# Moving early work between engines in a gated attention and low-rank expert block on one core

### What does this kernel compute?

```python
xn = layernorm(x)
t = Wt @ ctx; p = Wp @ xn; g = Wg @ ctx
att = sum(p * g, per group of channels)            # 8 groups
y = Wz (per group) @ (att * t)
x1 = x + tanh(g_xattn) * (groupnorm(y) * gn_w + gn_b + ctx)
h = layernorm(x1)
base = h @ W_base.T + b_base
lora = (h @ A_stack, weighted by the top 2 of softmax(h @ W_router.T)) @ B_stack * 2
out = x1 + tanh(g_ffn) * (base + lora)
```

### What was edited?

VectorE no longer forms tile 1 of batch 0's x + tanh(g) * ctx: ScalarE writes tanh(g) * ctx into `fin`, and GpSimd adds it to x. In VectorE's program all y statistics of batch 0 stand ahead of its sums of v * w_g; batch 1's first x1 tile stands ahead of the second residual of batch 0; `xt_low` of batch 1 stands ahead of `xd_low` of batch 2. ScalarE does `hct_high(0, 1)` ahead of `finish(0, 0)`. GpSimd's order of weight halves and reciprocal roots is changed, and `b_up`'s low part is made in two pieces. In every later batch `hct_low` of tile 1 stands between the two tiles of the next batch's x statistics.

```diff
--- before.py
+++ after.py
@@ -234,6 +234,8 @@
         x_rstd_ready = sem("x_rstd_ready")
         x_shift_ready = sem("x_shift_ready")
         w_sum_ready = sem("w_sum_ready")
+        ctx_scaled = sem("ctx_scaled")
+        second_sum_ready = sem("second_sum_ready")
         s_done = sem("s_done")
         s_scaled_ready = sem("s_scaled_ready")
         sn_ready = sem("sn_ready")
@@ -515,24 +517,30 @@
                                     base=0, pattern=[[-1, P]], channel_multiplier=1).then_inc(ident_ready, 1)
             pool.wait_ge(consts_ready, 1)
             rstd_x(0)
+            pool.wait_ge(ctx_scaled, 1)
+            pool.wait_ge(x_shift_ready, T)
+            nc.gpsimd.tensor_tensor(x_first[:, 1, :], x_first[:, 1, :], fin[:, :], ALU.add)\
+                .then_inc(second_sum_ready, 1)
             pool.wait_ge(wm_hi, 1)
             nc.gpsimd.tensor_tensor(w_m[1][:, :, :], w_m_full[:, :, :], w_m[0][:, :, :].bitcast(F32),
                                     ALU.subtract).then_inc(wm_ready, 1)
             rstd_group(0)
             pool.wait_ge(x1_ready, 1)
-            half_low(0, 0)
+            half_low(0, 0, 2)
+            half_low(0, 0, 2, 2)
             half_low(0, 1)
-            half_low(1, 0, 2)
             rstd_x(1)
-            half_low(1, 0, 2, 2)
             rstd_x1(0)
+            half_low(1, 0)
             half_low(1, 1)
             half_low(2, 0)
             half_low(2, 1)
             rstd_group(1)
             pool.wait_ge(up_hi, 1)
-            nc.gpsimd.tensor_tensor(b_up[1][:, :], b_up_raw[:, :], b_up[0][:, :].bitcast(F32), ALU.subtract)\
-                .then_inc(up_split, 1)
+            for h in range(HALVES):
+                at = slice(h * NF, (h + 1) * NF)
+                nc.gpsimd.tensor_tensor(b_up[1][:, at], b_up_raw[:, at], b_up[0][:, at].bitcast(F32), ALU.subtract)\
+                    .then_inc(up_split, 1)
             def step(i, prepare):
                 residual(i - 1)
                 if prepare:
@@ -684,6 +692,9 @@
             act.wait_ge(small_loaded, 16)
             nc.scalar.activation(tg[:, :], gates[:, :], ACT.Tanh).then_inc(tanh_done, 1)
             y_copy(0, 0)
+            act.wait_ge(tanh_done, 1)
+            act.wait_ge(c_sum_ready, T)
+            nc.scalar.activation(fin[:, :], ctx_of(0, 1), ACT.Copy, scale=tg[:, 0:1]).then_inc(ctx_scaled, 1)
             scale_s(0, 0)
             y_copy(0, 1)
             scale_s(0, 1)
@@ -694,6 +705,7 @@
             act.wait_ge(wp_loaded, 16)
             nc.scalar.activation(w_p[0][:, :, :], w_p_raw[:, :, :], ACT.Copy).then_inc(wp_hi, 1)
             half_high(0, 0)
+            act.wait_ge(second_sum_ready, 1)
             for t in range(T):
                 ctx_sum(1, t, fin[:, :])
                 ctx_column(1, t)
@@ -768,8 +780,8 @@
             exps(0, 1)
             context(2)
             x1_center(1, 0)
+            hct_high(0, 1)
             finish(0, 0)
-            hct_high(0, 1)
             xt_high(1, 0)
             xt_high(1, 1)
             x1_center(1, 1)
@@ -828,7 +840,8 @@
                 wait_ctx(dve, b, t)
                 wait_x(dve, b, t)
                 nc.vector.scalar_tensor_tensor(x_of(b)[:, t, :], ctx_of(b, t), tg[:, 0:1], x_of(b)[:, t, :],
-                                               ALU.mult, ALU.add).then_inc(w_sum_ready, 1)
+                                               ALU.mult, ALU.add)\
+                    .then_inc(w_sum_ready, T if is_batch(b, 0) else 1)
 
             def xd_low(b, h):
                 dve.wait_ge(xd_hi_ready, split_count(2, b, h + 1))
@@ -929,8 +942,13 @@
                         dve.wait_ge(c_sum_ready, T)
                     else:
                         dve.wait_ge(x1c_ready, count(T, b, 0))
-                        dve.wait_ge(resid_ready, count(T, b, 0))
-                dve.wait_ge(w_sum_ready, count(T, b, t + 1))
+                        dve.wait_ge(resid_ready, 1 if is_batch(b, 1) else count(T, b, 0))
+                elif is_batch(b, 1):
+                    dve.wait_ge(resid_ready, T)
+                if is_batch(b, 0) and t == 1:
+                    dve.wait_ge(second_sum_ready, 1)
+                else:
+                    dve.wait_ge(w_sum_ready, count(T, b, t + 1))
                 nc.vector.scalar_tensor_tensor(x1[:, t, :], y0[:, t, :], gn_scale[:, t:t + 1],
                                                x_of(b)[:, t, :], ALU.mult, ALU.add).then_inc(x1_ready, 1)
 
@@ -1025,15 +1043,15 @@
             center_s(0, 1)
             y_stat(0, 0)
             y_stat(0, 1)
+            y_stat(0, 2)
+            y_stat(0, 3)
             dve.wait_ge(tanh_done, 1)
             dve.wait_ge(gn_loaded, 16)
             nc.vector.tensor_scalar(gn_tg[:, :, :], gn_wb[:, :, :], tg[:, 0:1], None, ALU.mult)\
                 .then_inc(gn_tg_ready, 1)
-            y_stat(0, 2)
             dve.wait_ge(wg_loaded, 16)
             att_sum(0, 0)
             att_sum(0, 1)
-            y_stat(0, 3)
             y_means(0)
             dve.wait_ge(gn_tg_ready, 1)
             group_means(0)
@@ -1043,7 +1061,6 @@
             x1_sum(0, 0)
             group_shift(0)
             x1_stat(0, 0)
-            sum_inputs(0, 1)
             x1_sum(0, 1)
             x1_stat(0, 1)
             xt_low(0, 0)
@@ -1072,17 +1089,17 @@
             hct_low(0, 0)
             group_var(1)
             gate(0, 1)
-            residual_early(0, 1)
             group_scalars(1)
             x1_sum(1, 0)
             group_shift(1)
             x1_stat(1, 0)
+            residual_early(0, 1)
             x1_sum(1, 1)
             hct_low(0, 1)
             x1_stat(1, 1)
-            xd_low(2, 0)
             xt_low(1, 0)
             xt_low(1, 1)
+            xd_low(2, 0)
             xd_low(2, 1)
             cd_low_early(2, 0)
             cd_low_early(2, 1)
@@ -1106,10 +1123,9 @@
             y_stat(2, 3)
             y_means(2)
 
-            def next_stats(b):
-                for t in range(T):
-                    x_stat(b, t)
-                    x_scalars(b, t)
+            def next_stats(b, t):
+                x_stat(b, t)
+                x_scalars(b, t)
 
             def next_inputs(b):
                 sum_inputs(b, 0)
@@ -1130,9 +1146,10 @@
                 group_scalars(i)
                 new_residual(i)
                 if prepare:
-                    next_stats(i + 1)
+                    next_stats(i + 1, 0)
                 hct_low(i - 1, 1)
                 if prepare:
+                    next_stats(i + 1, 1)
                     next_inputs(i + 1)
 
             def step(i, prepare):
@@ -1328,7 +1345,7 @@
 
             def rest_up(b, t):
                 if t == 0 and is_batch(b, 0):
-                    pe.wait_ge(up_split, 1)
+                    pe.wait_ge(up_split, HALVES)
                 pe.wait_ge(hct_lo_ready, credited(T, b, t + 1))
                 for n in range(len(CHUNKS)):
                     last = up(t, n)
```

### What did one profiled run look like?

One profiled execution on the slowest core, in us unless ns is written; L12 is line 12 of the kernel. 1 busy time (PEld: TensorE's weight loads), 2 busy tenths in 40 slices (PEclk: granted clock), 3 DMA queues, 4 the chain that ended last, 5 costly groups with the idle time before them and its releaser, 6 DMA issues.

```text
span 372.1 us, 6247 instructions
## 1 busy us (share of the span) xinstructions
PE 363.9 (98%) x2146; PEld 344.6 (93%) x2146; DVE 240.9 (65%) x722; ACT 170.2 (46%) x283; POOL 177.3 (48%) x114
## 2 busy tenths in 40 slices
PE   8999899899999999999999999999999999999996
PEld 8676889798998999999999989999999999999996
DVE  1378989799588357875579476793578745553401
ACT  1456986505644566425735258244664251044030
POOL 0017998148714943288414845078241880032510
PEclk9999999899999999999999999999999999999999
DMA  7999913314704290315603173131913110001102
GB/s 253 375 385 385 389 58 113 114 57 151 245 26 147 84 291 22 114 56 160 234 0 123 46 262 133 56 113 56 276 63 112 57 59 0 2 0 56 58 0 113
DMA packets 20866, 48.80 MB, mean 131 GB/s; under 512 B 2160, under 2 KB 6384, under 8 KB 20848
## 3 DMA queue, kind: packets, MB, share of 16 engines
q1 hardware_dynamic: 20528, 48.54, 37.1%
q10 hardware_dynamic: 320, 0.03, 0.1%
HBM read 40.18 MB, written 8.39 MB: 131 GB/s over the span
## 4 chain that ended last, share of the span: by engine, by line
PE 83%; DVE 8%; issue 3%; POOL 2%; ACT 1%; DMA 1%; POOLq 0%; DVEq 0%
PE bank L1182 57%; PE bank L1192 9%; PE bank L1298 5%; PE bank L1268 4%; PE bank L1229 2%; PE bank L1212 2%; DVE x L934 2%; DVE resid L840 1%; DVE x_stats L940 1%; DMA x_w<-in_x 1%; POOL cd_lo L480 1%; PE bank L1353 1%; PE bank L1238 1%; PE bank L1222 0%; DVE x_w L830 0%
## 5 line engine op out<-in xcount | busy, mean ns | idle before, releaser
L1182 PE MATMUL bank<-w_ext_hi,xt_hi 128*128 128x384 f32 (+1 forms) x384 | 132.6, 345 | 0.0
L1182 PE MATMUL bank<-w_ext_lo,xt_hi 128*128 128x384 f32 (+1 forms) x384 | 129.8, 338 | 0.0
L1182 PE MATMUL bank<-w_ext_hi,xt_lo 128*128 128x384 f32 (+1 forms) x384 | 129.7, 338 | 0.0
L1182 PEld LDWEIGHTS bank<-w_ext_hi,xt_hi 128*128 128x128 f32 x384 | 72.8, 190 | 0.8 <-ACT s_scaled L608 0.3
L1182 PEld LDWEIGHTS bank<-w_ext_hi,xt_lo 128*128 128x128 f32 x384 | 72.6, 189 | 0.3
L1182 PEld LDWEIGHTS bank<-w_ext_lo,xt_hi 128*128 128x128 f32 x384 | 72.5, 189 | 0.0
L503 POOL TENSOR_TENSOR fin<-fin,resid 128x1024 f32<-128x1024 f32 x15 | 36.0, 2399 | 28.0 <-ACT fin L652 19.8
L652 ACT ACTIVATE fin<-bank,fin_shift,fin_scale 128x384 f32<-128x384 f32 (+1 forms) x45 | 25.3, 632 | 39.5 <-PE bank L1298 25.4
L480 POOL TENSOR_TENSOR cd_lo<-cd_raw,cd_hi 128x1024 fp32r<-128x1024 f32 x10 | 23.8, 2399 | 28.5 <-ACT cd_hi L596 28.5
L626 ACT ACTIVATE y<-x,x_neg_mean 128x1024 f32<-128x1024 f32 x16 | 18.5, 1154 | 33.5 <-DVE x_var L947 32.8
L497 POOL TENSOR_TENSOR resid<-x,tf_bias 128x1024 f32<-128x1024 f32 x14 | 33.2, 2393 | 0.6
(11 more groups left out here) (140 smaller groups left out, 697.6 us busy)
## 6 DMA issues: line engine op xcount, KB each, us to landing
out<-fin SPq DMA_DIRECT2D x15, 512.0 KB, 2.7
cd_raw<-in_ctx_cols SPq DMA_DIRECT2D x14, 512.0 KB, 7.4
xd_raw<-in_x_cols SPq DMA_DIRECT2D x14, 512.0 KB, 8.2
cs_raw<-in_ctx SPq DMA_DIRECT2D x14, 512.0 KB, 6.0
x_w<-in_x SPq DMA_DIRECT2D x14, 512.0 KB, 3.3
w_ext_raw<-in_w_ext_t SPq DMA_DIRECT2D x4, 768.0 KB, 14.1
w_ext_raw<-in_w_ext_t SPq DMA_DIRECT2D x2, 784.0 KB, 11.6
cd_first<-in_ctx_cols SPq DMA_DIRECT2D x4, 256.0 KB, 4.6
```

Source lines behind the costliest of these rows:

```text
L1182: last = nc.tensor.matmul(dst, w_at(weights[a], k), m_at(moving[c], k), start=(k == 0 and (a, c) == PARTS[0]), stop=(k == steps - 1 and (a ...
```

### How fast was the old version?

| what | value |
|---|---|
| time, median of 3 runs | 372.71 us (372.4 to 373.24) |
| the profiled execution's own time | 373.9 us |
| its span | 372.1 us |
| PE (TensorE matmul) busy | 363.9 us (98%) |
| PEld (weight loads) busy | 344.6 us (93%) |
| DVE (VectorE) busy | 240.9 us (65%) |
| ACT (ScalarE) busy | 170.2 us (46%) |
| POOL (GpSimd) busy | 177.3 us (48%) |

### What did the forecast say?

The prediction took VectorE's chain to bound the kernel: of TensorE's 4.6 us and VectorE's 3.3 us the smaller counts, less some 0.3 us for contention, nothing more from later batches. Forecast 369.7 us, range 368.2 to 371.3.

### Faster or slower?

New time over old: 0.990, so faster.

The kernel after the change took 369.48 us (median of 6 runs, 368.94 to 371.08); the kernel before, timed again beside it, 373.41 us. The ratio is 0.990, with a 95% interval of 0.9884 to 0.9917, which on 373.41 us is 3.1 to 4.3 us less, 3.7 us in the middle. One of the six executions of the kernel before took 380.31 us, in a second, slower state, and the ratio leaves it out.

The account below looks back on a forecast made before the run.

Parts of the forecast that it names:

- VectorE's chain: VectorE works without a gap from 71.1 to 87.9 us, setting batch 2's y products; moves 3.3 us earlier.
- TensorE's own gaps: TensorE's side, first 90 us: 1.3 + 1.4 + 1.6 + 0.3 for small waits, 4.6 us if all came back.
- 0.3 us for contention: Some 0.3 us taken off VectorE's 3.3 us gain for contention.
- the half clock behind the stall: Granted clock 0.84 for 10 us behind TensorE's stall at 71.47 us; 1.6 us that may also come back.
- the smaller sum: Of TensorE's 4.6 us and VectorE's 3.3 us, the smaller counts: 3.3 us.
- moving the second sum of x and gated ctx: Batch 0, tile 1: the 1.28 us sum leaves VectorE, so TensorE's 1.32 us wait before the transposes gives back about 1.3.
- GpSimd's end of splits: GpSimd's weight splits end at 60.6 us, hold the group's reciprocal root until then and bound VectorE's gain.
- the residual stepping aside: VectorE's 3.37 us residual goes behind batch 1's x1; with the wait for ScalarE, hct_low ends 3.3 us earlier.
- the end of the wait for ScalarE: VectorE no longer waits for ScalarE's 1.67 us finish; with the residual, hct_low ends near 68.1 instead of 71.4 us.
- later batches get nothing more: Later batches keep the gain and add none: VectorE has 5.6 us of slack in each.
- the clock could fall behind a longer stall ahead of the y products: TensorE meets a longer single stall near 85 us, the clock drops longer; then about 374 us; slower overall 0.05.

Follow-up runs that it names:

- the three swaps: Kernel before plus hct_high(0, 1) ahead of finish(0, 0), batch 1's first x1 ahead of the second residual, xt_low(1) ahead of xd_low(2): 372.48 us against 373.47.

### Why was the prediction right, and where its steps were not?

The forecast was 369.7 us, in 368.2 to 371.3; measured were 369.48 us, 3.7 us less than before by the ratio of 0.9900 (0.9884 to 0.9917). The main cause is that VectorE's chain lets TensorE begin the y products of batch 2 (its first matmuls on split ctx) 3.39 us sooner, counted from GpSimd's first weight split: 54.05 us instead of 57.44. The forecast had this mechanism and, nearly, this number; of what the number is made up it had two terms wrong. Its steps:

- That TensorE's own gaps (1.3 us ahead of batch 0's second transposes, 1.4 us for the low part of the gate product, 1.6 us of half clock) don't add up to the gain, because VectorE's chain sets when batch 2's y products start: right. In the kernel before they started at 88.03 us, 0.14 us behind VectorE's last low part of ctx; after the change at 83.93 us, 0.10 us behind it, with TensorE standing 1.1 us ahead. The forecast was 3.3 us less 0.3 us for contention.
- That the half clock behind the stall is worth nothing by itself: the forecast left its 1.6 us out of the smaller sum, and rightly by what was measured. With only the gate product's low part moved in the later batches, the kernel had the same stall of 1.41 us and full clock behind it, and started its y products 57.41 us after the first split, against 57.44 us with the half clock.
- That moving the second sum of x and gated ctx only gives back TensorE's wait, and VectorE's chain doesn't gain from it: wrong. With that sum moved alone the y products came 1.01 us sooner and the ratio was 0.9972 (0.9949 to 0.9995). The forecast took GpSimd's end of splits, 60.6 us, as fixed. But while VectorE ran the sum and the x1 tile behind it, two weight splits took 2.0 us each instead of 1.0; without the sum only one did. With the sum alone put back into the changed kernel, the splits lost 0.96 us, GpSimd stood another 1.03 us for batch 1's statistics, and the y products came 2.31 us later.
- That the residual stepping aside and the end of the wait for ScalarE give VectorE 3.3 us: mis-sized. Only the second held. With ScalarE's swap of the gate product's high part alone, the y products came 1.56 us sooner (ratio 0.9956, 0.9931 to 0.9981); with the residual's swap and one more added they came 1.79 us sooner, 0.23 more. Undisturbed the residual takes 1.22 us of its 3.37; the rest was a wait for GpSimd's 2.4 us of `b_up`, which the x1 tile put ahead of it inherited, so that residual and x1 together took 4.39 us instead of 4.65. The low part of `b_up` in two pieces gave 0.37 us more: made whole again in the changed kernel, x1 took 3.23 us instead of 2.11.
- So, added one after another, the 3.39 us are about 1.0 for the sum, 1.8 for the swaps and 0.4 for the two pieces. The shares depend on what else is changed, as the 2.31 us for the sum in the changed kernel show. 0.2 us are left that no run isolates; two runs (the three swaps alone, the sum put back) had a wait of 0.46 us on VectorE ahead of batch 2's first low part of ctx, whose cause is open. Nor does a run isolate the y statistics put first (from VectorE's first x statistics to the first split it took 15.08 us before and 14.85 after, but 14.77 in two kernels that lacked this part) or GpSimd's new order of weight halves and roots; from the first split to batch 1's root the changed kernel took 29.06 us, and the kernel before with only the sum moved 29.00.
- That later batches get nothing more: wrong for one execution. In the kernel before TensorE stood 0.82 us at 119 us for the low part of the gate product, which stood behind a statistic that waited 0.91 us for its load. With the low part between the statistics the stall went (0.85 us between the profiles), while VectorE still waited 0.65 us for the load. Of three other kernels without this part two had no stall there, since the load came in time, and one stood 0.8 us, so it is worth up to 0.8 us and sometimes nothing; timed alone its ratio was 0.9993 (0.9971 to 1.0014).
- That the clock could fall behind a longer stall ahead of the y products and undo the gain: it didn't in the changed kernel (a stall of 1.1 us, mean clock 0.999 or 1.000 in all six executions), but it did with the three swaps alone. There TensorE stood 1.8 us, the clock fell, and in the profiled execution 1.35 us went back.

The errors went both ways: the residual's term was too large, the sum, the two pieces and the later stall were left out. That the total still came within 0.3 us is luck in so far as they cancelled.

### What carries over to other kernels?

When an engine is busy for 98% of the span, look for the place where it comes out even with another engine's chain: a gap of the busy engine ahead of that place gives nothing back beyond what the other chain gives. Here TensorE's gaps and the half clock made 4.6 us, and the start behind them moved by VectorE's 3.39. Price an operation of VectorE with two full operands also by what it does to a GpSimd chain beside it, and the other way round: read the min and max of one instruction's duration, not its mean, and when an operation is swapped out of a collision, look at what is swapped into it. Cut the long piece on the engine off the path (GpSimd's 2.4 us in two) where the path's engine has to pass between.

### What did the runs show of the hardware?

- A GpSimd subtraction of 128 x 392 took 1.0 us, and 2.0 us when VectorE ran a sum of two full operands beside it; VectorE's x1 of 128 x 1024 took 1.28 us alone, 1.92 beside those pieces, 2.11 beside the first half of `b_up` and 3.17 to 3.23 us beside `b_up` whole, a piece of 2.4 us. The statistics of x, with one operand, kept their 1.27 to 1.29 us a pair in the stretches read here.
- The granted clock didn't follow from a stall's length. It fell to 0.50 from 72 to 75 us behind a stall of 1.41 us in the kernel before, and behind one of 1.83 us, with the three swaps alone, to a mean of 0.74 over 88 to 90 us and to 0.50 from 90 to 92; behind stalls of 1.41, 1.41, 1.47 and 1.51 us in four other runs it stayed at 1.00. By the Trainium skill, "TensorE: Matmul & The Clock Gate", section "What's actually happening", the clock has two levels, 1.2 and 2.4 GHz. By that 0.50 is the lower one, and 0.74 a mean over both.
- The start varies. VectorE began batch 0's first x statistics, as its load came in, at 15.03 us after the change and at 16.68 us with the three swaps, though both issue the same loads up to there; most of the delay passes on to the first split (29.88 and 32.04 us). A difference of under 2 us between two profiled spans says nothing of an edit until both are counted from a later common point.
